# Expert layer of a mixture-of-experts kernel: weights stationary in fixed buffers, h by features, stages two pairs apart, eight pairs a turn

## The chip, the cores and the metric

One core of one Trainium2 chip runs the whole program. The metric is the device time in microseconds (us) of one execution; lower is better. Engines are named as in the profile: PE (TensorE, with PEld for its weight loads), DVE (VectorE), ACT (ScalarE), POOL (GpSimd) and SP (SyncE, which here only issues DMAs).

## The reference, cut to what matters

The program computes a Mamba-2 layer over 8 sequences of 1024 tokens with 128 features, and then a mixture-of-experts layer over the same 8192 tokens. The first part (projections, causal convolution, state scan) is not touched. The second part is, per token x:

```
probs   = softmax(x @ router)            # 8 experts
w, idx  = top_k(probs, 2);  w = softmax(w)
gate    = x @ gating[e];  up = x @ up[e]         # 128 -> 256, for each expert e
h       = silu(gate) * up
out     = sum over the two chosen experts of  w[e] * (h @ down[e])   # 256 -> 128
```

All arithmetic is in float32. The program adds this to the output of the Mamba-2 layer.

## The kernel before, in words

The program has three stages. The first prepares weights, normalizes x, and computes routes and the slot of every (token, expert) pair. The second runs over the 8 sequences (`over_sequences`); beside it, POOL scatters each token's normalized row twice into the DRAM table `slots_d`, which is sorted by expert. The third is the expert layer. It is followed by a short sum: the two partial results of every token are read back from `moe_d`, added, and written out.

In the expert layer the sorted rows are cut into MP = 72 pieces that the code calls pairs. A pair is PS = 256 rows (two tiles of 128 tokens), all of one expert, whose number stands in `eid`. Every engine runs its own program over the 72 pairs by `over_pairs` (L228). It takes a list of stages with lags: in step p an engine runs, in the order of the list, each stage for pair p minus its lag. One turn is R = 4 steps; two turns are written out with constants, a loop runs the turns 2 to 17, and the rest is written out again. Functions given as `beside` run only in the loop, for one token tile each (64 in all): they reload x and add the normalized Mamba-2 output to it (`load_again` L326, `residual` L637 on ACT and L1209 on DVE).

For pair q the work goes through these functions:

- SP, lag 0: `slot_load` (L321) reads 256 rows of 132 floats into `rows`, one of 4 places. It waits until `destination` of pair q-4 is done with that place.
- PE, lag 0: `turn_x` (L828) transposes the two tiles of x into `bank[0]`.
- DVE, lag 0: `x_keep` (L1187) splits the transposed x into `x_hi` and `x_lo`, in the fp32r type; two places each.
- PE, lag 1: `gate_up` (L818) has x stationary and the weights moving: per tile of tokens, three matmuls of 512 columns (hi by hi, hi by lo, lo by hi), whose weights are picked out of `gu_hi` and `gu_lo` by a register with the expert's number. The result has tokens on the partitions: gate in columns 0 to 255 of a bank, up in 256 to 511.
- ACT, lag 1: `silu_pair` (L620), two instructions of 256 columns.
- DVE, lag 1: `hidden` (L1199), two instructions of 256 columns, which multiply silu(gate), up, and the routing weight of the token.
- PE, lag 2: `turn_h` (L834) transposes h, four blocks of 128 by 128, into `bank[6]`; ACT, lag 2: `hidden_keep` (L626) copies them to `ht`.
- DVE, lag 2: `destination` (L1194) copies the 256 target row numbers to `slot_st`, after the scatter of pair q-4 has landed.
- PE, lag 3: `down` (L843) multiplies h by the down weights, four float32 matmuls of 128 columns, which the profile shows as eight records. The bank is one of two (`bank[1]`, `bank[7]`), and it waits until `y_keep` of pair q-2 is done.
- ACT, lag 4: `y_keep` (L630) copies 256 columns to `ym`, one of 4 places.
- POOL: `moe_scatter` (L435) waits for `destination` and `y_keep` of the pair and issues two indirect DMAs (L440), one for each tile.

PE's order in step p is: gate_up of p-1, turn_x of p, turn_h of p-2, down of p-3. ACT's is y_keep of p-4, silu of p-1, hidden_keep of p-2, residual. DVE's is x_keep of p, destination of p-2, hidden of p-1, residual. All buffers and waits are written out by hand; nothing reorders them.

Of the kernel before, what the change touches and what calls it, by code (L numbers as in the profile page):

```python
# [19 lines left out]
F32 = mybir.dt.float32  # L20
# [33 lines left out]
TURN0, TURN1 = 2, MP // R  # L54
# [5 lines left out]
def program(nc, x, ln_w, ln_b, w_in_t, w_dt, conv_w, conv_b, dt_bias, a_log, d_skip, rms_w, w_out_t,  # L60
            router, gate_w, up_w, down_w, out):
    ctx = ExitStack()
    with ctx:
# [3 lines left out]
        def sem(name):  # L67
# [64 lines left out]
        slot_st = sb("slot_st", [P, R, K], I32)  # L132

# [25 lines left out]
        ym = [raw[:, r * 2 * D:(r + 1) * 2 * D] for r in range(R)]  # L159
        ht = [raw[:, (2 * R + u * 4) * P:(2 * R + u * 4 + 4) * P] for u in range(2)]  # L160
# [3 lines left out]
        x_again = [act[:, 3072 + r * D:3072 + (r + 1) * D] for r in range(R)]  # L164
# [11 lines left out]
        ld_slot = [sem(f"ld_slot{i}") for i in range(R)]  # L176
        st_moe = [sem(f"st_moe{i}") for i in range(R)]
        ld_again = [sem(f"ld_again{i}") for i in range(R)]
# [23 lines left out]
        (xt_done, xts_done, gu_done, silu_m, h_done, ht_done, hts_done, id_done, out_done, ym_done) = (  # L202
            sem(n) for n in ("xt_done", "xts_done", "gu_done", "silu_m", "h_done", "ht_done", "hts_done", "id_done",
                             "out_done", "ym_done"))
# [23 lines left out]
        def over_pairs(eng, stages, beside=()):  # L228


            def turn(m, checked):
                for r in range(R):
                    for fn, lag in stages:
                        if not checked or 0 <= m * R + r - lag < MP:
                            fn(m + (r - lag) // R, (r - lag) % R)
                    if not checked:
                        for fn in beside:
                            fn(m - TURN0, r)

            lags = [lag for _, lag in stages]  # L240
            assert (TURN1 - TURN0) * R == NT and 0 <= min(lags) and max(lags) <= R
# [4 lines left out]
            for m in range(TURN1, -(-(MP + max(lags)) // R)):  # L246
                turn(m, True)
# [15 lines left out]
        def _(sp):  # L263
# [56 lines left out]
            def slot_load(m, r):  # L320
                if not is_first(m):  # L321
                    sp.wait_ge(id_done, (m - 1) * R + r + 1)
                sp.dma_start(rows[:, r, :, :], slots_d[bass.ds((m * R + r) * PS, PS), :]
                             .rearrange("(p c) v -> p c v", c=2)).then_inc(ld_slot[r], 16)

            def load_again(m, r):  # L326
                sp.wait_ge(place_free, m * R + r + 1)
                sp.dma_start(x_again[r], x[:, tile_ix(m * R + r), :].rearrange("p a d -> p (a d)"))\
                    .then_inc(ld_again[r], 16)

            sp.sem_inc(place_free, R)
# [935 lines left out]
```

## Time and profile before

| | |
|---|---|
| time, median of 3 runs | 839.11 us (836.97 to 840.18) |
| the profiled execution's own time | 837.94 us |
| its span, first to last instruction | 836.2 us |
| PE busy | 652.2 us (78%) |
| DVE busy | 595.2 us (71%) |
| ACT busy | 462.8 us (55%) |
| POOL busy | 459.6 us (55%) |
| mean granted TensorE clock | 0.939 of 2.4 GHz |

The first stage takes the first 100 us or so, the sequences run to about 528 us, the expert layer from there to about 794 us, and the last sum and the stores to the end. Busy shares are of the whole span; each stage has limits of its own, so the views that follow are cut to the expert layer where a window is named.

### The profile page before, as it was taken

To read this page: it belongs to the slowest core of one execution; us is meant where nothing else is said; L and a number is where in the kernel's file an instruction comes from. 1 tells how busy PE (TensorE), PEld (TensorE's weight loads), DVE (VectorE), ACT (ScalarE), POOL (GpSimd) and SP (SyncE) were. 2 spreads that over 40 slices of the span, in tenths; PEclk is the share of its full clock that TensorE was granted. 3 is DMA by queue.
4 is the path that set the end of the run, shared out by engine and by line. 5 is a ranking of instruction groups with operands and counts; after the bars stand their busy time and mean duration, and the time that the engine had idled before them with its cause. 6 is when DMAs were issued, how large, how long until landed. Compare 5 with 4: busy or idle time off the path is not lost.

```text
span 836.2 us, 15618 instructions
## 1 busy us (share of the span) xinstructions
PE 652.2 (78%) x3782; PEld 536.4 (64%) x3783; DVE 595.2 (71%) x1486; ACT 462.8 (55%) x966; POOL 459.6 (55%) x615
## 2 busy tenths in 40 slices
PE   0794538899999999889989888698888888888400
PEld 0793226677777777667767767587777777777400
DVE  7787978987789788898888898455555555555222
ACT  0451527586676777776878775345555555555300
POOL 3000016666677677777777778155555555555643
PEclk9999999998899899999999999799999999999855
DMA  9950000000000000000000014133333333323099
GB/s 302 275 116 0 27 4 21 21 22 25 22 20 21 24 23 24 21 23 21 24 23 24 21 52 150 42 95 93 90 95 91 94 95 90 95 83 95 18 264 338
DMA packets 72134, 62.51 MB, mean 75 GB/s; under 512 B 9544, under 2 KB 65231, under 8 KB 72112
## 3 DMA queue, kind: packets, MB, share of 16 engines
q1 hardware_dynamic: 63408, 45.19, 20.1%
q0 software_dynamic: 8704, 17.06, 5.9%
q8 instruction: 9, 0.15, 0.1%
q14 instruction: 13, 0.11, 0.0%
HBM read 30.73 MB, written 32.54 MB: 76 GB/s over the span
## 4 chain that ended last, share of the span: by engine, by line
PE 40%; DVE 32%; issue 14%; ACT 5%; POOL 2%; SPq 2%; DMA 2%; DVEq 1%; another core or an unknown queue 1%; ACTq 0%; POOLq 0%
PE bank L824 13%; DVE act L999 10%; PE bank L831 6%; PE bank L850 4%; PE bank L745 3%; PE bank L667 3%; DVE yd_sb L1116 2%; PE bank L839 2%; SPq L341 2%; DVE x_hi L1189 2%; DVE x_lo L1191 2%; PE bank L657 2%; DVE yo_sb L1091 2%; DVE y_sb L1096 2%; DVE stats L874 1%
## 5 line engine op out<-in xcount | busy, mean ns | idle before, releaser
L440 POOL DMA_INDIRECT moe_d<-raw,slot_st x144 | 141.5, 982 | 126.2 <-issue 123.1
L414 POOL DMA_INDIRECT slots_d<-rows,slot_st x128 | 145.4, 1136 | 64.5 <-POOL rows L409 31.2
L999 DVE SCALAR_TENSOR_TENSOR act<-raw,taps,act 128x512 f32<-128x512 f32 x192 | 157.4, 825 | 9.3 <-ACT act L509 7.8
L394 POOL TENSOR_TENSOR xde<-xdt,e_end 128x256 f32<-128x256 f32 x64 | 45.2, 707 | 135.1 <-DVE xdt L1075 133.4
L1189 DVE CAST x_hi<-bank 128x256 fp32r<-128x256 f32 x72 | 30.6, 425 | 101.3 <-PE bank L831 91.4
L745 PE MATMUL bank<-xdt,m_sb 128*128 128x64 f32 x512 | 74.5, 291 | 34.9 <-DVE y_sb L1096 28.3
L745 PEld LDWEIGHTS bank<-xdt,m_sb 128*128 128x128 f32 x512 | 66.2, 202 | 39.4 <-DVE y_sb L1096 31.5
L824 PE MATMUL bank<-xw_hi,x_hi 128*128 x144 | 64.0, 444 | 28.6 <-DVE x_lo L1191 28.6
L850 PE MATMUL bank<-act,raw 128*128 x576 | 76.2, 275 | 0.2 <-ACT raw L635 0.2
L635 ACT ACTIVATE raw<-bank 128x256 f32<-128x256 f32 x72 | 28.2, 392 | 86.9 <-remote 80.2
L850 PEld LDWEIGHTS bank<-act,raw 128*128 128x128 f32 x576 | 70.0, 192 | 0.5 <-issue 0.4
L623 ACT ACTIVATE l_sb<-bank 128x256 f32<-128x256 f32 x144 | 47.3, 382 | 36.5 <-PE bank L824 36.4
L1203 DVE SCALAR_TENSOR_TENSOR m_sb<-l_sb,rows,bank 128x256 f32<-128x256 f32 x144 | 62.3, 475 | 1.1 <-issue 1.1
L502 ACT ACTIVATE raw<-bank,proj_b 128x512 f32<-128x512 f32 x64 | 44.1, 689 | 32.6 <-PE bank L712 30.8
L1075 DVE TENSOR_TENSOR xdt<-bank,dts 128x256 f32<-128x256 f32 x64 | 26.6, 416 | 49.5 <-PE bank L733 49.5
L568 ACT ACTIVATE sq<-yg 128x256 f32<-128x256 f32 x64 | 26.3, 410 | 60.9 <-DVE yg L1126 60.7
L824 PE MATMUL bank<-xw_lo,x_hi 128*128 x144 | 57.4, 398 | 0.0
L824 PE MATMUL bank<-xw_hi,x_lo 128*128 x144 | 57.3, 398 | 0.0
L824 PEld LDWEIGHTS bank<-xw_hi,x_hi 128*128 128x128 f32 x144 | 27.3, 190 | 40.4 <-issue 35.7
L509 ACT ACTIVATE act<-raw,cols,taps 128x512 f32<-128x512 f32 x64 | 52.0, 812 | 1.7
L712 PE MATMUL bank<-xw_hi,w_hi 128*128 (+1 forms) x96 | 48.5, 506 | 5.5 <-ACT raw L502 3.2
L529 ACT ACTIVATE l_sb<-bank 128x512 f32<-128x512 f32 x64 | 38.3, 599 | 21.9 <-PE bank L723 21.8
(231 smaller groups left out, 1738.2 us busy)
## 6 DMA issues: line engine op xcount, KB each, us to landing
slots_d<-rows SPq DMA_DIRECT2D x8, 1188.0 KB, 13.5
rows<-slots_d SPq DMA_DIRECT2D x72, 132.0 KB
act<-moe_d SPq DMA_DIRECT2D x12, 512.0 KB, 7.3
x_sb<-in_x SPq DMA_DIRECT2D x8, 512.0 KB, 6.5
act<-in_x SPq DMA_DIRECT2D x64, 64.0 KB
out<-x_sb SPq DMA_DIRECT2D x8, 512.0 KB, 7.3
moe_d<-raw,slot_st POOLq DMA_INDIRECT x144
slots_d<-rows,slot_st POOLq DMA_INDIRECT x128
```

The costliest lines, as they stand in the source:

```text
L414: nc.gpsimd.indirect_dma_start(out=slots_d, out_offset=bass.IndirectOffsetOnAxis(ap=slot_st[:, r, c:c + 1], axis=0), in_=rows[:, r, c, :], ...
L440: nc.gpsimd.indirect_dma_start(out=moe_d, out_offset=bass.IndirectOffsetOnAxis(ap=slot_st[:, r, c:c + 1], axis=0), in_=ym[r][:, c * D:(c + ...
L509: A(group_act(par)[:, t, :], proj[:, t, HALO:], ACT.Identity, bias=cb_c[:, t:t + 1], scale=taps[:, t, HALO:]).then_inc(tap0_done, 1)
L623: a = A(l_sb[:, r % 2, c * F:(c + 1) * F], bank[2 + 2 * (r % 2) + c][:, 0:F], ACT.Silu)
L712: m = mm(bank[0][:, :], w[:, c], v[:, bass.ds(b * SW + PADW + half * GT, GT)], start=(a == 0), stop=(a == 2))
L745: mm(bank[5][:, h * HD:(h + 1) * HD], m_sb[:, u, h * P:(h + 1) * P], xdt[:, u, h * HD:(h + 1) * HD], start=True, stop=True)
L824: gu = mm(bank[2 + 2 * (r % 2) + c][:, :], xs[:, r % 2, c * P:(c + 1) * P], w[:, bass.ds(ex * (2 * F), 2 * F)], start=(a == 0), stop=(a == 2))
L831: tp = nc.tensor.transpose(bank[0][:, c * P:(c + 1) * P], rows[:, r, c, 0:D], ident[:, :])
L850: o = mm(bank[1 + 6 * (r % 2)][:, c * D:(c + 1) * D], ht[r % 2][:, (2 * c + f) * P:(2 * c + f + 1) * P], dn_sb[:, bass.ds(ex * (2 * D) + f ...
L999: V.scalar_tensor_tensor(out=group_act(par)[:, t, :], in0=proj[:, t, k:k + GT], scalar=taps[:, t, k:k + 1], in1=group_act(par)[:, t, :], o ...
L1189: V.tensor_copy(x_hi[:, r % 2, :], bank[0][:, 0:PS]).then_inc(xhi_done, 1)
L1203: h = V.scalar_tensor_tensor(out=m_sb[:, r % 2, c * F:(c + 1) * F], in0=l_sb[:, r % 2, c * F:(c + 1) * F], scalar=rows[:, r, c, D + 1:D + ...
```

## The change

The experts' gate and up weights, split in a high and a low part, are kept together in `gu` (in `xw_lo`), 1024 floats a partition for each expert. SP gets a new stage, `expert_load`: for every pair it reads the expert's number into a register and copies that expert's 128 x 1024 floats (512 KB) from SBUF to one of NW = 4 fixed buffers `gu_w`. `gate_up` no longer reads the number: its weights come from `gu_w` and are now the stationary operand, x (256 tokens) moves, and the result has features on the partitions, so that h needs no transposes. `turn_h` and `hidden_keep` go. There are 12 matmuls of 256 columns where there were 6 of 512. `silu_pair` becomes one instruction of 512 columns, `hidden` one multiplication of 512 columns without the routing weight. The routing weight is applied by `y_keep`, now two instructions of 128 columns with a scale per partition, which `destination` copies to `weight_m` in an added small instruction. `y_keep` waits for `destination` too.

The lags grow: gate_up 1 to 2, silu and hidden 1 to 2, down 3 to 4, destination 2 to 4, y_keep 4 to 5. A turn has U = 8 steps, two are written out ahead of the loop and one behind it, and rows, slots, ym, x_again and their semaphores have 8 places. `turn_x` alternates between bank 0 and bank 6. The work beside the pairs starts one turn earlier, in the written-out turn 1.

```diff
+U = 8
+TURN0, TURN1 = 2, MP // U
+NW = 4
...
+        ym = [raw[:, r * 2 * D:(r + 1) * 2 * D] for r in range(U)]
+        ht = [act[:, 4096 + i * 2 * PS:4096 + (i + 1) * 2 * PS] for i in range(NW)]
-        gu_hi, gu_lo = xw_hi[:, 0:E * 2 * F], xw_lo[:, 0:E * 2 * F]
+        gu = xw_lo[:, 0:E * 4 * F].rearrange("p (e s n) -> p e s n", e=E, s=2)
+        rows_m = xw_hi[:, 0:U * K * ROW].bitcast(F32).rearrange("p (r c v) -> p r c v", r=U, c=K)
+        gu_w = [xw_hi[:, 4096 + i * 4 * F:4096 + (i + 1) * 4 * F] for i in range(NW)]
...
+                    if not isinstance(m, int) or TURN0 - 1 <= m < TURN1:
                         for fn in beside:
+                            fn(m - TURN0 + 1, r)
...
             def slot_load(m, r):
                 if not is_first(m):
+                    sp.wait_ge(id_done, (m - 1) * U + r + 1)
+                sp.dma_start(rows_m[:, r, :, :], slots_d[bass.ds((m * U + r) * PS, PS), :]
...
+            def expert_load(m, r):
+                if is_first(m) and r < 1:
+                    sp.wait_ge(gu_lo_done, 1)
+                    sp.wait_ge(eid_done, 1)
+                if not (is_first(m) and r < NW):
+                    sp.wait_ge(gu_done, m * U + r - NW + 1)
+                ex = sp.value_load(eid[0:1, bass.ds(m * U + r, 1)], min_val=0, max_val=E - 1)
+                sp.dma_start(gu_w[r % NW].bitcast(F32), xw_lo[:, bass.ds(ex * (4 * F), 4 * F)].bitcast(F32))\
+                    .then_inc(ld_gu[r % NW], 16)
...
-            over_pairs(sp, [(slot_load, 0)], [load_again])
+            over_pairs(sp, [(slot_load, 0), (expert_load, 2)], [load_again])
...
             def silu_pair(m, r):
-                for c in range(2):
-                    a = A(l_sb[:, r % 2, c * F:(c + 1) * F], bank[2 + 2 * (r % 2) + c][:, 0:F], ACT.Silu)
+                A(l_sb[:, r % 2, :], bank[2 + 2 * (r % 2)][:, :], ACT.Silu).then_inc(silu_m, 1)
+            def y_keep(m, r):
+                act_e.wait_ge(id_done, m * U + r + 1)
+                act_e.wait_ge(out_done, m * U + r + 1)
                 for c in range(2):
+                    y = A(ym[r][:, c * D:(c + 1) * D], bank[1 + 6 * (r % 2)][:, c * D:(c + 1) * D], ACT.Copy,
+                          scale=weight_m[:, r, c:c + 1])
+                y.then_inc(ym_done, 1)
...
-            over_pairs(act_e, [(y_keep, 4), (silu_pair, 1), (hidden_keep, 2)], [residual])
+            over_pairs(act_e, [(y_keep, 5), (silu_pair, 2)], [residual])
...
             def gate_up(m, r):
-                ex = expert(m, r)
-                pe.wait_ge(xts_done, m * R + r + 1)
+                pe.wait_ge(ld_gu[r % NW], 16 * (m * (U // NW) + r // NW + 1))
+                pe.wait_ge(xts_done, m * U + r + 1)
+                if not (is_first(m) and r < 2):
+                    pe.wait_ge(h_done, m * U + r - 1)
                 for c in range(2):
-                    for a, (xs, w) in enumerate(((x_hi, gu_hi), (x_hi, gu_lo), (x_lo, gu_hi))):
-                        gu = mm(bank[2 + 2 * (r % 2) + c][:, :], xs[:, r % 2, c * P:(c + 1) * P],
-                                w[:, bass.ds(ex * (2 * F), 2 * F)], start=(a == 0), stop=(a == 2))
+                    for f in range(2):
+                        for a, (part, xs) in enumerate(((0, x_hi), (0, x_lo), (1, x_hi))):
+                            o = part * 2 * F + c * F + f * P
+                            g = mm(bank[2 + 2 * (r % 2) + c][:, f * PS:(f + 1) * PS], gu_w[r % NW][:, o:o + P],
+                                   xs[:, r % 2, :], start=(a == 0), stop=(a == 2))
...
-            over_pairs(pe, [(gate_up, 1), (turn_x, 0), (turn_h, 2), (down, 3)])
+            over_pairs(pe, [(gate_up, 2), (turn_x, 0), (down, 4)])
...
+            def hidden(m, r):
+                dve.wait_ge(silu_m, m * U + r + 1)
+                V.tensor_tensor(ht[r % NW], l_sb[:, r % 2, :], bank[3 + 2 * (r % 2)][:, :], ALU.mult)\
+                    .then_inc(h_done, 1)
             def destination(m, r):
                 if not is_first(m):
                     dve.wait_ge(st_moe[r], 16 * 2 * m)
+                V.tensor_copy(weight_m[:, r, :], rows_m[:, r, :, D + 1])
+                V.tensor_copy(slot_m[:, r, :], rows_m[:, r, :, D]).then_inc(id_done, 1)
...
-            over_pairs(dve, [(x_keep, 0), (destination, 2), (hidden, 1)], [residual])
+            over_pairs(dve, [(x_keep, 0), (hidden, 2), (destination, 4)], [residual])
```

## Rows read from the trace of the kernel before

**Rows 1.** Stretches: A:B, length, PE, PEld, DVE, ACT, POOL busy, PEclk, DMA share, GB/s.

```profile
560.00:740.00 180.00, 160.90 (x1035) 138.96 (x1033) 103.76 (x311) 95.86 (x260) 101.09 (x104) 1.00 0.32 93
...
3.00:11.00 8.00, 0.00 (x0) 0.00 (x0) 6.56 (x34) 0.00 (x0) 4.24 (x14) 1.00 1.02 417
797.00:817.00 20.00, 0.00 (x0) 0.00 (x0) 4.90 (x4) 0.00 (x0) 11.10 (x5) 0.50 1.19 294
```

**Rows 2.** Groups by form, 560 to 740 us: busy us, mean ns | idle before.

```profile
L440 POOL DMA_INDIRECT moe_d<-raw,slot_st x104 | 102.2, 982 | 79.2 <-issue 79.2
...
L1203 DVE SCALAR_TENSOR_TENSOR m_sb<-l_sb,rows,bank 128x256 f32<-128x256 f32 x104 | 45.0, 475 | 0.0
...
L628 ACT ACTIVATE raw<-bank 128x512 f32<-128x512 f32 x52 | 31.6, 607 | 0.0
...
L642 ACT ACTIVATE act<-act,tok 128x128 f32<-128x128 f32 x52 | 26.0, 499 | 0.0
...
L1189 DVE CAST x_hi<-bank 128x256 fp32r<-128x256 f32 x52 | 22.1, 425 | 71.9 <-PE bank L831 66.9 <-issue 5.0
...
L824 PEld LDWEIGHTS bank<-xw_hi,x_hi 128*128 128x128 f32 x103 | 19.3, 188 | 27.7 <-issue 23.9
...
L1214 DVE SCALAR_TENSOR_TENSOR x_sb<-x_sb,tok,act 128x128 f32 x51 | 17.8, 349 | 3.2
```

**Rows 3.** Timeline, 599 to 607 us: start, duration, engine, line, operation [idle before].

```profile
599.97 0.49 PE L824 MATMUL bank<-xw_hi,x_hi 128*128 x1 [0.66 <-DVE x_lo L1191]
...
602.13 1.06 PE L850 MATMUL bank<-act,raw 128*128 x8
...
602.94 0.47 PE L824 MATMUL bank<-xw_hi,x_hi 128*128 x1
...
603.90 0.98 POOL L440 DMA_INDIRECT moe_d<-raw,slot_st  x1 [0.30 <-issue]
...
604.42 0.38 PE L831 MATMUL bank<-ident,rows 128*128 128x128 f32 x2
...
604.63 0.60 PE L839 MATMUL bank<-ident,m_sb 128*128 128x128 f32 x4
...
605.07 1.06 PE L850 MATMUL bank<-act,raw 128*128 x8
605.74 0.38 ACT L635 ACTIVATE raw<-bank 128x256 f32<-128x256 f32 x1 [2.43 <-remote]
605.86 0.42 DVE L1189 CAST x_hi<-bank 128x256 fp32r<-128x256 f32 x1 [1.97 <-PE bank L831]
...
606.89 0.49 PE L824 MATMUL bank<-xw_hi,x_hi 128*128 x1 [0.76 <-DVE x_lo L1191]
606.96 0.98 POOL L440 DMA_INDIRECT moe_d<-raw,slot_st  x1 [2.08 <-issue]
```

**Rows 4.** Timeline, 783 to 796 us: the last pairs and the first load behind them.

```profile
783.82 1.43 PE L850 MATMUL bank<-act,raw 128*128 x10
...
785.38 0.98 POOL L440 DMA_INDIRECT moe_d<-raw,slot_st  x1 [0.30 <-issue]
787.54 0.66 ACT L635 ACTIVATE raw<-bank 128x256 f32<-128x256 f32 x2 [3.68 <-remote]
...
792.63 0.98 POOL L440 DMA_INDIRECT moe_d<-raw,slot_st  x1 [0.31 <-issue]
```

**Rows 5.** Chain that ended last, its pieces in time: start, length, what.

```profile
531.96 2.92 PE bank L824 x6
...
746.51 3.43 another core or an unknown queue
```

**Rows 6.** Timeline, 544 us: the first scatter of the stage.

```profile
544.13 0.99 POOL L440 DMA_INDIRECT moe_d<-raw,slot_st  x1 [18.12 <-issue]
```

**Rows 7.** Lines 816 and 328, 560 to 740 us: count, duration ns least/median/most.

```profile
L816 PEldq TENSOR_LOAD <-eid x103: 296/302/316, 560.1 to 737.5; - x103
...
L328 SPq DMA_DIRECT2D act<-in_x x51: 4/333/717, 562.4 to 736.8; - x51
```

More of the change, by code:

```diff
@@ L175, in program @@
         scat = [sem(f"scat{i}") for i in range(R)]
-        ld_slot = [sem(f"ld_slot{i}") for i in range(R)]
-        st_moe = [sem(f"st_moe{i}") for i in range(R)]
-        ld_again = [sem(f"ld_again{i}") for i in range(R)]
+        ld_slot = [sem(f"ld_slot{i}") for i in range(U)]
+        ld_gu = [sem(f"ld_gu{i}") for i in range(NW)]
+        st_moe = [sem(f"st_moe{i}") for i in range(U)]
+        ld_again = [sem(f"ld_again{i}") for i in range(U)]
         ld_sum = [sem(f"ld_sum{i}") for i in range(8)]
@@ L231, in turn @@
             def turn(m, checked):
-                for r in range(R):
+                for r in range(U):
                     for fn, lag in stages:
-                        if not checked or 0 <= m * R + r - lag < MP:
-                            fn(m + (r - lag) // R, (r - lag) % R)
-                    if not checked:
+                        if not checked or 0 <= m * U + r - lag < MP:
+                            fn(m + (r - lag) // U, (r - lag) % U)
+                    if not isinstance(m, int) or TURN0 - 1 <= m < TURN1:
                         for fn in beside:
-                            fn(m - TURN0, r)
+                            fn(m - TURN0 + 1, r)
             lags = [lag for _, lag in stages]
-            assert (TURN1 - TURN0) * R == NT and 0 <= min(lags) and max(lags) <= R
+            assert (TURN1 - TURN0 + 1) * U == NT and 0 <= min(lags) and max(lags) <= U
             for m in range(TURN0):
@@ L245, in over_pairs @@
                 turn(m, False)
-            for m in range(TURN1, -(-(MP + max(lags)) // R)):
+            for m in range(TURN1, -(-(MP + max(lags)) // U)):
                 turn(m, True)
@@ L620, in silu_pair @@
             def silu_pair(m, r):
[L621 to L635 removed]
+                act_e.wait_ge(gu_done, m * U + r + 1)
+                A(l_sb[:, r % 2, :], bank[2 + 2 * (r % 2)][:, :], ACT.Silu).then_inc(silu_m, 1)
+            def y_keep(m, r):
+                act_e.wait_ge(id_done, m * U + r + 1)
+                act_e.wait_ge(out_done, m * U + r + 1)
+                for c in range(2):
+                    y = A(ym[r][:, c * D:(c + 1) * D], bank[1 + 6 * (r % 2)][:, c * D:(c + 1) * D], ACT.Copy,
+                          scale=weight_m[:, r, c:c + 1])
+                y.then_inc(ym_done, 1)
             def residual(m, r):
@@ L830, in turn_x @@
                 for c in range(2):
[L831 removed]
+                    tp = nc.tensor.transpose(bank[6 * (r % 2)][:, c * P:(c + 1) * P], rows_m[:, r, c, 0:D], ident[:, :])
                 tp.then_inc(xt_done, 1)
[L834 to L841 removed]
             def down(m, r):
[L844 to L845 removed]
+                ex = pe.value_load(eid[0:1, bass.ds(m * U + r, 1)], min_val=0, max_val=E - 1)
+                pe.wait_ge(h_done, m * U + r + 1)
                 if not (is_first(m) and r < 2):
[L847 removed]
+                    pe.wait_ge(ym_done, m * U + r - 1)
                 for c in range(2):
                     for f in range(2):
[L850 removed]
+                        o = mm(bank[1 + 6 * (r % 2)][:, c * D:(c + 1) * D],
+                               ht[r % NW][:, f * PS + c * P:f * PS + (c + 1) * P],
                                dn_sb[:, bass.ds(ex * (2 * D) + f * D, D)], start=(f == 0), stop=(f == 1))
                 o.then_inc(out_done, 1)
[L854 removed]
+            over_pairs(pe, [(gate_up, 2), (turn_x, 0), (down, 4)])
         @block.vector
```

89 lines of the change are left out of this document (27 added, 62 removed).

## The prediction, made before the changed kernel ran

> **What bounds the kernel now.** I read the stretches first. From 560 to 740 us PE is busy 160.9 of 180 us at full granted clock (2.4 GHz), while DVE, ACT and POOL are busy 96 to 104 us and the DMA engines 0.32 of the time [rows 1]. 52 pairs pass in it, so a pair takes 180 / 52 = 3.46 us; over the whole stage it is (792.63 - 544.13 - 1.29) / 71 = 3.48 us from the first scatter to that of the last pair [rows 4, 6]. The timeline then shows that steps differ. One step runs from 599.97 to 602.94, 2.97 us, and PE never waits in it. The next runs from 602.94 to 606.89, 3.95 us, with 0.76 us of waiting for x_lo at its end [rows 3]. Two pairs take 6.92 us, so PE's own work (2 x 2.97 = 5.94) is 0.98 us short of the period.
>
> The 0.98 us come from a late signal. The down matmuls end at 602.13 + 1.06 = 603.19, but y_keep, which waits for them, starts at 605.74. turn_x ends at 604.80, but x_keep starts at 605.86 [rows 3]. POOL has no gap but its usual 0.30 us within a burst of four scatters, each 0.98 + 0.30 = 1.28 us apart; the fourth ends at 604.88, 0.86 us before y_keep starts. At the end of the stage PE's last down ends at 785.25 with nothing behind it, and y_keep starts at 787.54, 1.17 us after a scatter that ended at 786.37 [rows 4]. So PE's completions reach the other engines late while POOL works off its queue and waits for the next pair. No row says why. The period is then POOL's: four scatters less the last gap (4 x 1.28 - 0.30 = 4.82), 0.86 to y_keep, 0.38 for it, 0.84 until the next scatter: 6.90 against the 6.92 seen.
>
> The short lag lets this cost PE time: x_keep and x_lo (2 x 0.42) must fit beside turn_h and down of one step, so a late turn_x signal stops PE at once.
>
> **The change part by part.**
>
> PE. Removed: turn_h, from 604.63 to 605.07, 0.44 us a pair [rows 3]. turn_x keeps 0.21 (604.42 to 604.63), down keeps 0.81 (602.13 to 602.94) [rows 3]. gate_up now takes 599.97 to 601.48, that is 2.97 - 0.21 - 0.44 - 0.81 = 1.51 us, for six matmuls of 512 columns. The new one moves as many columns (12 x 256), but with 12 weight loads instead of six. Nearest row for a matmul that brings a load of 128 x 128 and streams 256 column passes: a float32 down matmul, eight of them in 1.06 us, the last of which is itself 0.28, so 0.78 / 7 = 0.111 us each [rows 3]. 12 x 0.111 + 0.10 for the first = 1.43 us. The upper end is each load paid in full: 0.188 us [rows 2] x 12 = 2.26 us. I take 1.43, because down sustains 0.111 us though its loads too are far longer than that. PE's step: 1.43 + 0.21 + 0.81 = 2.45 us (upper end 3.28).
>
> The load of 0.188 us does not limit down's pace; the Trainium skill (TensorE: Matmul & The Clock Gate, "LDWEIGHTS (loading the stationary operand)") puts a load at P / 1.2 ns, 107 ns for 128 columns, shorter than the record and in line with the 0.111 us pitch. By that rule 12 loads are 1.28 us and gate_up stays near 1.4 us; by the recorded length it would be 2.26 us, which is rival C.
>
> POOL. Unchanged: two scatters a pair, 2 x (0.982 + 0.30) = 2.56 us [rows 2, 3]. POOL becomes the longest engine.
>
> ACT. hidden_keep goes (0.607 [rows 2]). silu becomes one instruction of 512 columns, like that copy 0.61. y_keep becomes two, each between half and all of 0.38, so 0.4 to 0.76, I take 0.5; residual 0.50 [rows 2, 3]. Sum 1.6, at most 1.9: hidden beside PE.
>
> DVE. x_keep 0.85, hidden between 0.475 and 2 x 0.475, I take 0.75, residual 0.35 [rows 2]. destination is now two small copies. No row of this list has them; I bound them by residual, 0.35 each. Sum 2.2 to 2.85, likely 2.3: beside PE. The late parts are no longer on the path. x_lo is ready 1.64 (end of turn_x) + 0.85 = 2.5 us into a step and is needed two steps on, at 2 x 2.56 = 5.1; h, behind it on DVE, is ready at 3.25 and is needed at 5.1 for the bank. The reserve of 1.9 us or more exceeds the 0.98 lost now.
>
> SP and the DMA engines. This is what the change adds. SP issues a third DMA in each step and reads a register ahead of it. The read takes 0.302 us on PE [rows 7], and an issue is 0.33 long, at most 0.72 [rows 7]. With 0.2 to 0.3 us of waits and registers around each, a step is 3 x 0.58 + 0.55 = 2.3 us, at worst 3 x 0.9 + 0.55 = 3.3. The next slot load is queued behind the expert load, which waits for gate_up of four pairs before. With 8 places the rows arrive well ahead, so this wait is hidden.
>
> The DMA engines now work 0.32 x 3.46 = 1.11 us a pair [rows 1]. The expert load is 524 KB in packets of 4 KB. No row copies SBUF to SBUF. Bounds: 417 GB/s, loads of x in packets of the same size [rows 1], 1.26 us; and twice that time, if source and destination share what limits it, 2.51 us. I take 1.26, since all traffic of large packets in the trace runs at that rate. Sum 2.37 us a pair, 0.93 of the time of a pair at POOL's pace. It is issued when gate_up of four pairs before ends, 4 x 2.56 - 1.43 = 8.8 us ahead of its use.
>
> For SBUF to SBUF only the skill has a price: the Trainium skill (DMA: Bandwidth & Descriptors, "Where 436 GB/s comes from") lets the fabric's 435 GB/s bind such a copy. By it the load is an estimated 1.2 us.
>
> Start. gate_up of pair 0 now starts at 531.96 on a half clock and takes 2.92 us with what follows; the first scatter starts at 544.13 [rows 5, 6]. The expert load comes third in SP's order and is wanted about then, so gate_up starts at about 532.4. Then follow 2.8 (half clock), two steps of gate_up and turn_x (1.66 each), down 0.81, y_keep and its signals 0.7, and 1.2 to the scatter: 541.2. turn_x of the first pairs no longer waits behind gate_up. I take 541.5.
>
> End. From the last scatter's end (793.61) to the end of the span are 42.6 us, unchanged [rows 4]. Leaving the loop costs 3.43 us now [rows 5]; I put 7 us for it and for the longer written-out code together with the few times that POOL runs dry.
>
> Sum: 541.5 + 72 x 2.56 (184.3) + 7 - 0.3 + 42.6 = 775.1 us of span. The profiled execution's time is 1.74 us over its span (837.94 - 836.2) and the median 1.17 us above that, so **778 us**, 61 us less than before.
>
> **The rivals.**
>
> A, the transfers or SP set the pace. The three DMAs share the engines with POOL's scatters, and 0.93 of their time leaves little for the uneven arrival of 512 KB blocks; or SP's issues stretch to the long end. At 3.0 us a pair: 541.5 + 216 + 7 + 42.3 + 2.9 = 810 us. For it: both sums lie close to POOL's. Against: four buffers deep.
>
> B, the late signal stays the clock. The period of 6.90 us above holds no PE work at all. With y_keep 0.1 to 0.4 longer it is 3.5 to 3.6 us a pair, and the time 541.5 + 72 x 3.5 + 42.3 + 2.9 = 839 us: no change. For it: rows 4, where PE has nothing to do and is still heard late. Against: it comes when POOL waits, and a PE at 2.45 us keeps ahead of a POOL at 2.56, so that POOL hardly waits.
>
> C, the weight loads set gate_up's pace: PE 3.28 us a pair, some 541.5 + 236 + 7 + 42.3 + 2.9 = 830 us, 1.1% faster.
>
> D, the other side: slower. The copy from SBUF to SBUF runs at half rate or less. At 2.51 us it makes 3.62 us a pair with the other traffic, and 541.5 + 261 + 7 + 42.3 + 2.9 = 855 us. It decides from a load of 3.48 - 1.11 = 2.37 us, below 221 GB/s; from there the transfers alone exceed today's period. For it: no row shows both ends in SBUF. Against: the read and write side are both met by every other transfer at 417 GB/s, one at a time.
>
> **How the numbers follow.** Forecast 0.56, A 0.19, B 0.07, C 0.08, D 0.10. The forecast's own range is 771 to 795 (no 7 us at the low end, 2.7 us a pair at the high end). The range that holds 8 in 10 runs from 769 to 822, through A up to 3.15 us a pair. Faster by over 0.5%, about what a measurement of this kernel can tell from no change: the forecast, A and C, 0.83; within 0.5% B, 0.07; slower D, 0.10.
>
> **What would show it.** Right: scatters 1.28 us apart through bursts far longer than four; PE waiting for POOL's side or for nothing, with gate_up 1.4 us long and no gap for x_lo; expert loads landing within 9 us of their issue; first scatter near 541.5. Wrong: PE waiting at gate_up for the expert load (A or D, by DMA share over 0.95), y_keep starting 0.9 us after a burst every two pairs (B), or first-to-last gate_up matmuls over 2.2 us (C).

## The result and the profile after

| | before | after |
|---|---|---|
| time, median (lowest to highest) of 10 runs each | 836.66 us (830.39 to 840.18) | 862.09 us (855.6 to 868.32) |
| ratio after / before, 95% interval | | 1.0316 (1.0272 to 1.0359) |
| profiled execution's own time, span | 837.94, 836.2 us | 859.91, 857.9 us |
| mean granted TensorE clock | 0.939 | 0.912 |

The kernel became 3.2% slower; 778 us was forecast, and the range ended at 822. The stretches ahead of the first scatter and behind the last came out as forecast: the first scatter starts at 543.42 us (541.5 forecast), and from the last one's end (813.80 + 0.98) to the end of the span are 43.1 us (42.6). Nearly all of the miss lies between them: 271.4 us for 72 pairs, where 191 were forecast.

The same stretch as [rows 1], and the groups of it that answer to [rows 2]:

```profile
560.00:740.00 180.00, 140.64 (x1010) 131.95 (x1008) 83.52 (x270) 69.50 (x181) 91.84 (x93) 0.92 0.63 214
```

```profile
L456 POOL DMA_INDIRECT moe_d<-raw,slot_m x93 | 91.8, 988 | 87.3 <-ACT raw L646 61.9 <-issue 24.1 <-DVE slot_m L1211 1.2
...
L838 PE MATMUL bank<-x_hi,xw_hi 128*128 128x256 f32 x368 | 84.5, 312 | 23.8 <-DMA xw_hi<-xw_lo 14.9 <-DVE act L1204 7.1 <-issue 1.7
...
L1196 DVE CAST x_hi<-bank 128x256 fp32r<-128x256 f32 x45 | 19.0, 422 | 87.5 <-remote 54.9 <-PE bank L845 26.4 <-issue 6.2
```

No engine is full: POOL, the new bound by forecast, is busy half the time. 93 scatters in 180 us are 3.87 us a pair (3.46 before). PE works 140.6 us and the DMA engines 0.63 of the time. The waits that grew are POOL's for y_keep and DVE's for PE's transpose. The timeline of one cycle (start, duration, engine, line, operation, idle before) shows what they are:

```profile
616.24 0.98 POOL L456 DMA_INDIRECT moe_d<-raw,slot_m  x1 [4.47 <-ACT raw L646]
...
617.43 0.60 PE L845 MATMUL bank<-ident,xw_hi 128*128 128x128 f32 x2
...
618.07 0.42 DVE L1196 CAST x_hi<-bank 128x256 fp32r<-128x256 f32 x1 [1.06 <-issue]
...
619.54 0.26 DVE L1211 CAST slot_m<-xw_hi 128x2 int32<-128x2 f32 x1
...
619.83 0.62 ACT L646 ACTIVATE raw<-bank,weight_m 128x128 f32<-128x128 f32 x2 [1.19 <-DVE slot_m L1211]
...
620.07 0.28 PE L838 MATMUL bank<-x_hi,xw_hi 128*128 128x256 f32 x1
...
620.19 0.38 PE L845 MATMUL bank<-ident,xw_hi 128*128 128x128 f32 x2
...
622.60 0.28 PE L838 MATMUL bank<-x_hi,xw_hi 128*128 128x256 f32 x1
622.62 0.72 SPq L340 DMA_DIRECT2D xw_hi<-xw_lo  x1
622.68 0.98 POOL L456 DMA_INDIRECT moe_d<-raw,slot_m  x1 [0.31 <-issue]
623.38 0.31 PE L845 MATMUL bank<-ident,xw_hi 128*128 128x128 f32 x1 [0.51 <-issue]
624.07 0.71 SPq L345 DMA_DIRECT2D act<-in_x  x1
624.82 0.27 PE L845 MATMUL bank<-ident,xw_hi 128*128 128x128 f32 x1 [1.12 <-issue]
...
624.95 0.60 ACT L639 ACTIVATE l_sb<-bank 128x512 f32<-128x512 f32 x1 [4.50 <-remote]
625.00 0.42 DVE L1196 CAST x_hi<-bank 128x256 fp32r<-128x256 f32 x1 [5.04 <-remote]
625.45 0.48 ACT L655 ACTIVATE act<-act,tok 128x128 f32<-128x128 f32 x1
...
625.94 0.50 SPq L340 DMA_DIRECT2D xw_hi<-xw_lo  x1
...
626.46 0.16 DVE L1211 CAST slot_m<-xw_hi 128x2 int32<-128x2 f32 x1
...
626.66 0.62 ACT L646 ACTIVATE raw<-bank,weight_m 128x128 f32<-128x128 f32 x2 [0.73 <-DVE slot_m L1211]
...
628.12 0.98 POOL L456 DMA_INDIRECT moe_d<-raw,slot_m  x1 [4.46 <-ACT raw L646]
```

From the first row on six scatters follow one another 0.30 us apart (a run of scatters, from here on), then come 4.46 us without one; the cycle is 628.12 - 616.24 = 11.88 us for three pairs. The transpose of 620.19 is done by 620.57, but x_keep starts at 625.00, 1.34 us after the run has ended (622.68 + 0.98 = 623.66). The gate_up whose last matmul starts at 620.07 is heard by silu at 624.95. Around the run's last scatter PE's and SP's own instructions drag too: the two matmuls of turn_x start 1.44 us apart (both together took 0.21 before [rows 3]), and SP's issues last 0.72 and 0.71 us, afterwards 0.50 and 0.44.

Not everything in a run is late. The transposes of 617.43 end 1.79 us into it, at 618.03, and x_keep starts at 618.07. And DVE's small copy of 619.54, 3.3 us into the run, is heard by ACT's y_keep at once, at 619.83. The kernel before does the same: its run began at 600.04, and x_keep starts 0.04 us behind the transposes of 601.48, while those of 604.42 wait until the run has ended [rows 3].

```profile
601.48 0.38 PE L831 MATMUL bank<-ident,rows 128*128 128x128 f32 x2
...
601.90 0.42 DVE L1189 CAST x_hi<-bank 128x256 fp32r<-128x256 f32 x1 [0.73 <-PE bank L831]
```

From 560 to 740 us of the kernel before this alternates without exception: 26 pairs whose transposes end some 1.8 us into a run are heard 0.04 us later, and 26 whose transposes end at the run's fourth scatter or up to 0.1 us behind it are heard 1.0 to 1.1 us after the run's end. So in these rows PE's results pass during the first two scatters of a run and are held later on; the hold begins somewhere between 1.8 and 3.1 us into the run (the down matmuls that end at 603.19 are held). The changed kernel has a few exceptions both ways.

So the pace is 2.56 + (gap - 0.30) / n, with n pairs in a run of scatters and the gap behind it. Before: 2.56 + (2.08 - 0.30) / 2 = 3.45 [rows 3]. After: 2.56 + (4.46 - 0.30) / 3 = 3.95; other runs are of four scatters, and the mean is 3.87. Runs got longer, but the gap more than doubled. It consists of 1.29 us to silu (0.86 to y_keep before), 0.98 in which ACT works off silu and residual, which stand ahead of the next y_keep in its order, 0.73 in which y_keep waits for DVE's `destination`, queued behind x_keep and hidden, 0.62 for y_keep in two instructions (0.38 before), and 0.84 as before: 4.46.

PE's clock falls as well. In the chain that ended last (start, length, what), twelve matmuls of gate_up take 1.42 us early in the stage and 2.90 us after a wait. The granted clock of these two stretches is 1.00 and 0.50, that is 2.4 and 1.2 GHz. What this costs no run isolates.

```profile
547.20 1.42 PE bank L838 x12
...
583.14 6.12 another core or an unknown queue
...
590.91 2.90 PE bank L838 x12
```

### The profile page after: what moved, and what is told of

It is laid out like the page before. It is cut to its first block, busy times and chain, and to the rows that moved or that the text cites. A ratio compares the mean times of both kernels' runs of the same rounds, so it can differ in the third digit from the quotient of the medians.

```text
span 857.9 us, 15618 instructions
## 1 busy us (share of the span) xinstructions
PE 648.1 (76%) x3926; PEld 550.5 (64%) x3927; DVE 584.4 (68%) x1486; ACT 438.9 (51%) x894; POOL 457.7 (53%) x615
## 4 chain that ended last, share of the span: by engine, by line
DVE 27%; PE 20%; issue 19%; SPq 13%; ACT 8%; another core or an unknown queue 5%; DMA 3%; POOL 2%; DVEq 1%; ACTq 1%; POOLq 0%
DVE act L1005 8%; SPq L339 3%; SPq L329 3%; PE bank L838 3%; PE bank L680 3%; PE bank L758 3%; SPq L340 2%; SPq L345 2%; SPq L357 2%; PE bank L670 2%; DVE yd_sb L1122 2%; PE bank L761 1%; DVE yo_sb L1097 1%; DVE stats L880 1%
## 5 line engine op out<-in xcount | busy, mean ns | idle before, releaser
L456 POOL DMA_INDIRECT moe_d<-raw,slot_m x144 | 142.2, 987 | 146.6 <-ACT raw L646 88.0
L838 PE MATMUL bank<-x_hi,xw_hi 128*128 128x256 f32 x576 | 131.7, 311 | 35.4 <-DMA xw_hi<-xw_lo 22.5
L838 PEld LDWEIGHTS bank<-x_hi,xw_hi 128*128 128x128 f32 x576 | 102.7, 207 | 42.9 <-issue 19.7
L855 PE MATMUL bank<-act 128*128 x576 | 85.6, 290 | 20.3 <-issue 16.4
L855 PEld LDWEIGHTS bank<-act 128*128 128x128 f32 x576 | 77.8, 205 | 25.3 <-issue 25.0
L639 ACT ACTIVATE l_sb<-bank 128x512 f32<-128x512 f32 x72 | 43.0, 597 | 95.0 <-remote 60.1
L838 PE MATMUL bank<-x_lo,xw_hi 128*128 128x256 f32 x288 | 86.2, 299 | 0.0
L646 ACT ACTIVATE raw<-bank,weight_m 128x128 f32<-128x128 f32 x144 | 44.8, 363 | 74.0 <-DVE slot_m L1211 33.1
L838 PEld LDWEIGHTS bank<-x_lo,xw_hi 128*128 128x128 f32 x288 | 59.9, 208 | 0.0
L1204 DVE TENSOR_TENSOR act<-l_sb,bank 128x512 f32<-128x512 f32 x72 | 49.1, 682 | 8.6 <-issue 3.4
L545 ACT ACTIVATE l_sb<-bank 128x512 f32<-128x512 f32 x64 | 38.3, 598 | 21.3 <-PE bank L736 21.1
```

Source lines behind the costliest of these rows:

```text
L456: nc.gpsimd.indirect_dma_start(out=moe_d, out_offset=bass.IndirectOffsetOnAxis(ap=slot_m[:, r, c:c + 1], axis=0), in_=ym[r][:, c * D:(c + ...
L646: y = A(ym[r][:, c * D:(c + 1) * D], bank[1 + 6 * (r % 2)][:, c * D:(c + 1) * D], ACT.Copy, scale=weight_m[:, r, c:c + 1])
L838: g = mm(bank[2 + 2 * (r % 2) + c][:, f * PS:(f + 1) * PS], gu_w[r % NW][:, o:o + P], xs[:, r % 2, :], start=(a == 0), stop=(a == 2))
L855: o = mm(bank[1 + 6 * (r % 2)][:, c * D:(c + 1) * D], ht[r % NW][:, f * PS + c * P:f * PS + (c + 1) * P], dn_sb[:, bass.ds(ex * (2 * D) + ...
L1204: V.tensor_tensor(ht[r % NW], l_sb[:, r % 2, :], bank[3 + 2 * (r % 2)][:, :], ALU.mult)\
```

## The experiments

Every time stands beside runs of the kernel before on the same chip, whose medians were 839.8 (runs 1 to 4), 842.7 (5 to 8), 840.6 (9 to 12), 841.2 (13 to 16) and 839.1 us (17, 18). The pace is the length of 560 to 740 us (560 to 700 for the last two) by the pairs whose scatters lie in it, to about 0.04 us. A single run has no interval. Runs 1, 2, 15 and 17 leave out the choice of an expert's weights for most pairs, and runs 5, 13, 17 and 18 the rows' places.

| run | kernel | time, us | ratio to before (95%) | us a pair |
|---|---|---|---|---|
| 1 | after, few expert loads | 856.42 | single run | 3.71 |
| 2 | after, loads of 64 KB | 855.98 | single run | 3.75 |
| 3 | after, loads issued by ACT | 862.53 | 1.0276 (1.0183 to 1.037) | 3.91 |
| 4 | after's order, tokens stationary | 844.09 | 1.0069 (1.003 to 1.0108) | 3.60 |
| 5 | after, plain stores | 795.18 | single run | 3.00 |
| 6 | after, gap 0.70 us | 847.92 | single run | 3.83 |
| 7 | run 4, gap 0.70 us | 838.41 | 0.9943 (0.9906 to 0.9981) | 3.50 |
| 8 | before, gap 0.70 us | 841.08 | 0.9976 (0.9938 to 1.0015) | 3.53 |
| 9 | after, gap 0.96 us | 827.01 | 0.9821 (0.9784 to 0.9857) | 3.43 |
| 10 | run 4, gap 0.96 us | 822.14 | 0.9752 (0.9705 to 0.9798) | 3.21 |
| 11 | before, gap 0.96 us | 818.83 | 0.975 (0.9709 to 0.9791) | 3.21 |
| 12 | after, gap 1.17 us | 837.39 | single run | 3.40 |
| 13 | before, plain stores | 796.95 | single run | 2.98 |
| 14 | after, stages one pair apart | 853.03 | 1.013 (1.0058 to 1.0202) | 3.75 |
| 15 | run 9, few expert loads | 815.17 | single run | 3.21 |
| 16 | before, gap 0.79 us | 833.76 | 0.9913 (0.9873 to 0.9953) | 3.53 |
| 17 | run 5, few expert loads | 764.37 | single run | 2.55 |
| 18 | run 5, loads issued by ACT | 775.27 | single run | 2.69 |

**Runs 1 to 4: is it the expert load?** My first theory was SP, which the chain of waits showed without a pause in places; the rival was the load's bytes.

```diff
-                if not (is_first(m) and r < NW):
-                    sp.wait_ge(gu_done, m * U + r - NW + 1)
+                if not (is_first(m) and r < NW):
+                    return                                  # run 1; gate_up waits for loads of pairs 0 to 3
...
-                sp.dma_start(gu_w[r % NW].bitcast(F32), xw_lo[:, bass.ds(ex * (4 * F), 4 * F)]...)
+                sp.dma_start(gu_w[r % NW][:, 0:w].bitcast(F32), xw_lo[:, bass.ds(ex * (4 * F), w)]...)   # run 2
...
-            over_pairs(act_e, [(y_keep, 5), (silu_pair, 2)], [residual])
+            over_pairs(act_e, [(expert_load, 0), (y_keep, 5), (silu_pair, 2)], [residual])               # run 3
```

> The changed kernel with the expert load issued for the first four pairs alone; later pairs multiply by whatever stands in the four buffers, so the part left out is the choice of the expert's gate and up weights after pair 3. Everything else is as changed. Theory SP (the five instructions of the load on SP, each slow while POOL works off scatters back to back, make SP the bound at 3.9 us a pair): SP keeps two transfers a pair, the bound passes to PE (2.5 us) or POOL (2.6 us), the stage runs at 2.6 to 3.0 us a pair and the kernel takes 780 to 805 us. Rival bytes (the 512 KB of each load fill the DMA engines): the same 780 to 805 us. Rival late signals (PE's completions are seen late whenever POOL has a run of scatters, and this sets the cycle as before): 3.4 to 3.5 us a pair, 830 to 840 us.

> The changed kernel with every instruction of the expert load kept on SP, but after pair 3 each load moves 128 of the 1024 values of a partition (64 KB in place of 512 KB), so most of the expert's gate and up weights are those of an earlier pair. Theory SP: SP's work is the same, so the pace stays near 3.9 us a pair, and the time is 850 to 865 us. Rival bytes: as without loads, 780 to 805 us. Anything between is the share of each.

> The changed kernel with the whole expert load (wait, register read, transfer) issued from ACT's queue, just ahead of y_keep of each step, and not from SP's; same bytes, same output. Theory SP: SP is free; ACT carries 1.9 us of activations a pair and some 0.7 to 1.2 us of issue, so PE, POOL or ACT set the pace at 2.7 to 3.2 us and the kernel takes 785 to 820 us. If ACT's own register instructions are slow in the same phases as SP's were, 830 to 870 us. Rival bytes: the transfers are the same, so 855 to 865 us.

Both theories fell at once: without loads the kernel still takes 856 us, and moving them changes nothing. The third number, 830 to 840 us for late signals, was missed too. Run 1's trace gave the next theory, for there x_keep waited for up to 5.8 us and in most such cases started only after a run of six scatters.

In run 4 the product form of the kernel before goes into the changed order: turn_h at lag 3 on PE, hidden_keep at lag 3 on ACT, silu and hidden in halves.

```diff
-            over_pairs(pe, [(gate_up, 2), (turn_x, 0), (down, 4)])
+            over_pairs(pe, [(gate_up, 2), (turn_x, 0), (turn_h, 3), (down, 4)])
```

> The changed kernel's order (stages two pairs apart, eight pairs a turn, four buffers of ht, sum of rows at step 5) with the gate and up product of the kernel before: tokens stationary, the expert's weights read in place by a register, h turned by PE and copied by ACT at lag 3, no expert load. Theory SP: SP has two transfers a pair, PE needs 2.97 us of work a pair (the unpaced step of the kernel before), so the stage runs at 3.0 to 3.1 us and the kernel takes 800 to 815 us, faster than before. Rival late signals: the wait for PE's late completions comes back whatever the lags, 3.4 to 3.5 us a pair, 830 to 840 us. Rival bytes says nothing on the size here, but no load is left, so it also allows 800 to 815 us.

At 844 us, the forecast of 800 to 815 was wrong too: a longer order by itself gains nothing. The 830 to 840 us expected of the rival were missed by 4.

**Run 5: take the indirect scatters away.**

```diff
-                    nc.gpsimd.indirect_dma_start(
-                        out=moe_d, out_offset=bass.IndirectOffsetOnAxis(ap=slot_m[:, r, c:c + 1], axis=0),
-                        in_=ym[r][:, c * D:(c + 1) * D], ...).then_inc(st_moe[r], 16)
+                    turn = 0 if is_first(m) else m - 1
+                    nc.gpsimd.dma_start(moe_d[bass.ds((turn * U + r) * PS + c * P, P), :],
+                                        ym[r][:, c * D:(c + 1) * D]).then_inc(st_moe[r], 16)
```

> The changed kernel with each of the two scatters of a pair replaced by a plain transfer of the same 64 KB from POOL's queue to 128 successive rows, so the rows' places are left out; the counts, waits and bytes stay. The runs before showed that neither the expert load's bytes nor its instructions on SP set the pace (856 us without loads), while PE's completions reach DVE and ACT only when a run of scatters has ended (six back to back in the run without loads, 7.7 us, x_keep idle 3.7 us). Theory bursts (while POOL works off indirect scatters back to back, PE's and SP's signals are held up; a longer order lets longer runs gather): without indirect scatters nothing is late and the stage runs at PE's or SP's own pace, 2.5 to 3.1 us a pair, 770 to 805 us. Rival (the signals are late for another reason, and POOL's runs are only its backlog): 3.8 to 4.0 us a pair again, 850 to 862 us.

As the theory of held signals had it: 795 us, and x_keep starts 0.03 us behind its transposes, as two pieces of its chain show:

```profile
620.20 0.23 PE bank L843 x2
...
620.46 0.44 DVE x_hi L1194
```

Run 5 changes two things at once, though. A plain store takes POOL 0.54 us where a scatter took 0.98, and the stores come two by two, with a pause of 1.86 us (median) and never under 1.0 us between. What plain stores without a pause would do, no run shows.

**Runs 6 to 8: a gap in POOL's scatters.** One more POOL instruction after each pair, for nothing but the pause, with a wait for the one of the pair before:

```diff
+                if not (is_first(m) and r < 1):
+                    pool.wait_ge(spaced, m * U + r)
+                    pool.sem_inc(scatters, 1)
+                nc.gpsimd.memset(xde[:, :, :].rearrange("p a n -> p (a n)")[:, 0:512], 0.0).then_inc(spaced, 1)
```

> The changed kernel with one more POOL instruction after the two scatters of each pair, a memset of 128x512 (by the memsets at the start some 0.5 us), on a buffer that is free by then. Theory bursts, if any other POOL work between scatters lets the signals through: runs of at most two scatters, POOL needs 2.6 + 0.5 = 3.1 us a pair and sets the pace, 72 pairs cost 220 us in place of 280 us, 800 to 820 us: the kernel gets faster by more work. If a gap of 0.5 us is too short: 860 to 900 us, since the 0.5 us comes on top of every pair. Rival (backlog only): 862 us or somewhat more.

> The kernel of the fourth run (tokens stationary in the changed order, 844 us) with the same memset after each pair's scatters. Theory bursts with a gap that is long enough: POOL at 3.1 us and PE at 2.97 us a pair, 800 to 820 us. Gap too short, or rival backlog: 844 to 880 us.

> The kernel before with the same memset after each pair's scatters. Its runs are four scatters, 6.92 us for two pairs. Theory bursts with a gap that is long enough: runs of two, the pace goes to 3.0 to 3.2 us a pair, 805 to 825 us. Gap too short, or rival backlog (PE's work is what gates): 837 to 870 us.

Runs 6 and 7 came out between the two numbers expected, faster than without a gap (848 against 862 us, measured beside different runs of the kernel before, and 838 against 844), and run 8 shows no difference from the kernel before, though POOL does 72 x 0.55 = 40 us more in each. Run 6's timeline shows why it was too little; POOL's rows, with the engines that wait:

```profile
638.66 0.98 POOL L457 DMA_INDIRECT moe_d<-raw,slot_m  x1 [0.31 <-issue]
639.63 0.55 POOL L464 MEMSET xde<- 128x512 f32 x1
640.35 0.98 POOL L457 DMA_INDIRECT moe_d<-raw,slot_m  x1 [0.17 <-issue]
641.64 0.98 POOL L457 DMA_INDIRECT moe_d<-raw,slot_m  x1 [0.30 <-issue]
642.61 0.55 POOL L464 MEMSET xde<- 128x512 f32 x1
643.48 0.42 DVE L1201 CAST x_hi<-bank 128x256 fp32r<-128x256 f32 x1 [5.78 <-remote]
```

The pause of 0.70 us (639.64 to 640.35) lets nothing through; x_keep runs 0.86 us after the last scatter's end (642.62).

**Runs 9 to 12: a longer gap.** A second memset, of 256 columns (runs 9 to 11) or 512 (run 12).

> The changed kernel with two memsets (128x512 and 128x256) after each pair's scatters, so that 1.0 to 1.1 us lies between one pair's last scatter and the next pair's first. In the runs before, held signals arrive 0.6 to 1.1 us after the last scatter of a run has ended, and a gap of 0.70 us (one memset) let none through. Theory bursts, read from those rows: a gap of 1.05 us ends nearly every run after one pair, a signal is at most 3.2 us late, stages two pairs apart stand that, and POOL sets the pace at 2.27 + 1.05 = 3.3 us a pair: 820 to 832 us, 14 to 28 us below the run with one memset although POOL works more. If what helped there was only less of a backlog, every further memset costs its own 0.3 us a pair: 850 to 875 us.

> Tokens stationary in the changed order (844 us without, 838 us with one memset) with the two memsets. Theory bursts: 3.3 us a pair, above PE's 2.97, 822 to 834 us. Rival: 845 to 860 us.

> The kernel before (841 us with one memset) with the two memsets. Its stages lie one pair apart, so a signal 3.2 us late stops PE in nearly every step. Theory bursts: at 3.3 us a pair if the lateness can be borne, 825 to 835 us; since its order gives little room, more likely 3.4 to 3.7 us a pair, 835 to 860 us.

> The changed kernel with two memsets of 128x512, a gap of 1.3 us. Theory bursts: every run ends after one pair, POOL at 3.6 us a pair sets the pace, 842 to 852 us, some 20 us above the gap of 1.05 us and no signal over 3.3 us late. Rival: above 860 us.

The gap of 0.96 us turns all three kernels into faster ones than the one before, by 1.8 to 2.5%, with more instructions and nothing taken away. Between runs 8 and 11 only the second memset and its wait differ, so it is the length of the pause that counts. Run 11, the kernel before with two memsets a pair, is the fastest that keeps the computation. No run of scatters in it is longer than one pair, and the transposes (612.32 at their end) reach x_keep at 612.61, 0.68 us after the run's end:

```profile
610.95 0.98 POOL L441 DMA_INDIRECT moe_d<-raw,slot_st  x1 [0.30 <-issue]
...
611.92 0.55 POOL L448 MEMSET xde<- 128x512 f32 x1
611.94 0.38 PE L837 MATMUL bank<-ident,rows 128*128 128x128 f32 x2
...
612.39 0.33 POOL L449 MEMSET y_sb<- 128x256 f32 x1
...
612.61 0.42 DVE L1195 CAST x_hi<-bank 128x256 fp32r<-128x256 f32 x1 [1.08 <-PE bank L837]
...
612.89 0.98 POOL L441 DMA_INDIRECT moe_d<-raw,slot_st  x1 [0.17 <-POOL y_sb L449]
...
616.11 0.98 POOL L441 DMA_INDIRECT moe_d<-raw,slot_st  x1 [0.17 <-POOL y_sb L449]
```

POOL sets the pace there: 616.11 - 612.89 = 3.22 us. My expectation for run 11 leaned the wrong way (835 to 860 us more likely). With 1.17 us (run 12) the changed kernel is slower than with 0.96, as expected, though by less than I put (842 to 852 us). The table's window hides it; from the second scatter of the stage to the last the pace is 3.44 us a pair in run 12 and 3.39 in run 9.

**Runs 13 to 16: what the change is worth with and without the holds.** Run 13 is run 5's edit on the kernel before; run 15 joins runs 1 and 9; run 16 has memsets of 512 and 64 columns. Run 14:

```diff
-            over_pairs(pe, [(gate_up, 2), (turn_x, 0), (down, 4)])
+            over_pairs(pe, [(gate_up, 1), (turn_x, 0), (down, 2)])
...
-            over_pairs(sp, [(slot_load, 0), (expert_load, 2)], [load_again])
+            over_pairs(sp, [(slot_load, 0), (expert_load, 1)], [load_again])
...
-            over_pairs(act_e, [(y_keep, 5), (silu_pair, 2)], [residual])
+            over_pairs(act_e, [(y_keep, 3), (silu_pair, 1)], [residual])
...
-            over_pairs(dve, [(x_keep, 0), (hidden, 2), (destination, 4)], [residual])
+            over_pairs(dve, [(x_keep, 0), (hidden, 1), (destination, 2)], [residual])
```

> The kernel before with both scatters of a pair replaced by plain transfers of the same bytes to successive rows, as in the fifth run, so the rows' places are left out. Theory bursts: no signal is late, PE's own work of 2.97 us a pair sets the pace (the step of 2.97 in the rows of before) and the kernel takes 790 to 805 us; against the changed kernel's 795 us this says what the change is worth where nothing is held up. If the short PE step of the prediction (2.45 us against 2.97) were real there, the changed kernel would be 25 to 35 us ahead, which needs 820 to 830 us here. Rival (the kernel before is paced by something else than held signals): 835 to 840 us.

> The changed kernel with its stages one pair apart again (gate and up 1, down 2, sum of rows to POOL at 3 on ACT, destination 2, expert load 1); all the rest as changed. Theory order (stages two apart let more pairs gather in front of POOL, so runs of six or eight scatters with longer holds): runs shrink to four scatters, 3.4 to 3.6 us a pair, 830 to 845 us. Rival (the new product form with its twelve weight loads and its expert load suffers more from each hold, whatever the order): 855 to 870 us.

> The changed kernel with the gap of 1 us after each pair (827 us) and the expert load for the first four pairs alone, so the choice of weights after pair 3 is left out. Theory: with the holds short, the late arrival of the load (14 us of PE's waits in 140 us) is what still makes runs of two pairs; without it POOL's 3.23 us a pair holds throughout, 812 to 820 us. Rival (the load costs nothing here either): 825 to 830 us.

> The kernel before with memsets of 128x512 and 128x64 after each pair's scatters, a gap of 0.80 to 0.85 us between the known 0.70 (none let through, 841 us) and 0.96 (all let through 0.61 to 0.73 us after the run's end, 819 us). If the gap needs only to outlast the 0.73 us: POOL at 2.27 + 0.83 = 3.10 us a pair, 805 to 815 us. If it needs 0.1 to 0.2 us more than that: holds return in part, 820 to 840 us.

Run 13: 797 us against 795 for the changed kernel, so with nothing held up the change as built gains nothing that single runs could show. Run 14: 853 us, between the two theories; the lags account for 9 of the 25 us by the times, and for 16 if each time is taken by the kernel before beside it (1.013 against 1.032). Its runs are mostly of four scatters, as before, but the gap behind them is 2.5 to 2.8 us in place of 2.1. In the cycle below y_keep starts 1.05 us after the run's end, with nothing ahead of it on ACT and no wait for `destination`:

```profile
615.43 0.98 POOL L456 DMA_INDIRECT moe_d<-raw,slot_m  x1 [0.30 <-issue]
...
617.46 0.63 ACT L646 ACTIVATE raw<-bank,weight_m 128x128 f32<-128x128 f32 x2 [3.60 <-PE bank L855]
...
618.92 0.98 POOL L456 DMA_INDIRECT moe_d<-raw,slot_m  x1 [2.51 <-issue]
```

Run 15: 815 us, one run; once holds are short, the load costs about 12 us (827 in run 9). Run 16: a gap of 0.79 us lets signals through in some cycles only.

**Runs 17 and 18: where the short PE step went.** Run 17 joins runs 5 and 1, run 18 joins 5 and 3.

> The changed kernel with plain transfers in place of the scatters and the expert load for the first four pairs alone: the rows' places and, after pair 3, the choice of weights are left out. With plain transfers and all loads the stage ran at 3.00 us a pair, SP without a pause between its instructions and PE idle 0.15 to 0.24 us ahead of each pair's gate_up; the kernel before ran at 3.0 us too. If the load (its issue or its bytes) set that 3.00, PE's own step is left, 2.6 to 2.8 us a pair, 770 to 785 us. If PE's step or the chain turn_x, x_keep, gate_up sets it, 793 to 797 us again.

> The changed kernel with plain transfers in place of the scatters (rows' places left out) and every expert load issued from ACT's queue in place of SP's. If SP's step (0.56 + 0.48 + 0.15 + 0.49 + 0.44 us and small ones, 3.0 in all) is what set 3.00 us, the time falls towards that of the run with few loads, 770 to 788 us. If the bytes set it (282 GB/s, DMA share 0.82), or ACT with 1.9 us of work and some 1.1 us of issue, it stays at 792 to 805 us.

PE's own step appears in run 17, at 764 us. Its gate_up starts:

```profile
619.90 0.37 PE L837 MATMUL bank<-x_hi,xw_hi 128*128 128x256 f32 x1
...
622.43 0.37 PE L837 MATMUL bank<-x_hi,xw_hi 128*128 128x256 f32 x1
...
624.96 0.37 PE L837 MATMUL bank<-x_hi,xw_hi 128*128 128x256 f32 x1
```

Run 18 moves the same bytes as run 5 and is 20 us faster, so SP's step was what made 3.00 us in run 5, and not the bytes; the DMA share then rises to 0.95. SP's issues in run 5, first, and the stretch 600 to 640 us of run 18, second:

```profile
621.20 0.49 SPq L340 DMA_DIRECT2D xw_hi<-xw_lo  x1
621.89 0.44 SPq L345 DMA_DIRECT2D act<-in_x  x1
622.53 0.56 SPq L329 DMA_DIRECT2D xw_hi<-slots_d  x1
624.17 0.50 SPq L340 DMA_DIRECT2D xw_hi<-xw_lo  x1
```

```profile
600.00:640.00 40.00, 39.80 (x333) 38.65 (x332) 28.34 (x92) 22.61 (x60) 16.17 (x31) 1.00 0.95 322
```

## Why the prediction was wrong

**The step that failed** is the sentence against rival B: the late signal "comes when POOL waits, and a PE at 2.45 us keeps ahead of a POOL at 2.56, so that POOL hardly waits". With it fell the main term of the sum, 72 x 2.56 us and 7 more: 191 us forecast, 271.4 measured. It is the other way round. PE's signals are held from about the end of a run's second scatter on and arrive 0.6 to 1.5 us after the run's end. A POOL that never pauses therefore starves its own source: no stage sees PE's newest results, the queue in front of POOL runs dry, and only then do they arrive. Runs 9 to 11 show that the spacing of the scatters does it, for a pause of 0.96 us makes each kernel faster; run 5 agrees, and runs 1 and 3 exclude the load as the cause. Why the chip behaves so, no run says. B had the right clock but was priced with a gap longer by y_keep alone and two pairs a run, 839 us.

The trace that the prediction read shows the hold's start as well, and the prediction passed over it: "late while POOL works off its queue" fits the transposes of 604.42, but not those of 601.48, in the same run.

**The reserve of two pairs** (1.9 us or more) was counted against the loss of 0.98 us a cycle, not against the length of a hold. The hold grows with the run, and the transpose of 620.19 was heard 4.4 us late. Run 4 shows that the longer order alone wins nothing (844 us), run 14 that it costs 9 to 16 us in the changed kernel. The rest of the 25 us no run divides further.

**The added wait.** The prediction did not price that y_keep now waits for `destination`, which DVE reaches last in its step, behind two functions that wait for others. The timeline puts 0.73 us of the 4.46 us gap there, 0.73 / 3 = 0.24 us a pair of the pace's growth of 0.41. The 0.98 us for silu and residual, which the longer lags put ahead of y_keep at the hold's end, are as much a part of it. No run undoes the wait alone, so its price is read and not shown.

**PE's step**: predicted 2.45, measured 2.53 (run 17), with twelve matmuls in 1.50 us (619.90 to 621.40) against 1.43. Rival C is out: the record of a load's length is no cost.

**SP's step**: 2.3 predicted, at worst 3.3; measured 3.0 in run 5, where the register read takes 0.48 us (median) and not 0.30. This was rival A's second half, and in run 13 against run 5 it eats all of PE's gain. Run 18, where ACT issues the load and no indirect scatter is left, took 775 us. That this is near the forecast of 778 is chance: its scatter term, 2.56 us a pair, belongs to scatters that run 18 does not have.

**The transfers**: run 17 works the DMA engines 0.44 of 2.53 us, run 18 0.95 of 2.69 us; the difference, 1.44 us, is the expert load, 1.26 predicted. Rival D (2.51) is out: in the changed kernel the share is only 0.63.

**Start and end** were right within 2 us and 0.5 us.

**The ranges** do not follow from their own terms. With 2.7 us a pair the forecast's upper end is 541.5 + 194.4 + 7 + 42.3 + 2.9 = 788 us and not 795, and 3.15 us a pair gives 820.5 and not 822.

## What to carry to other kernels

If an engine's results are seen late, ask what the late ones have in common, and which ones are not late, before giving the pipeline more slack: slack does not help against a hold that grows with the backlog, and more backlog makes the hold longer. A saturated engine can be worse than one with pauses; here 0.88 us of useless work a pair made the kernel before 2.5% faster. And when limits lie within 20% of each other (SP 3.0, PE 2.5, POOL 2.6 us), count every instruction of the engine with the least work, the register read too.

## What the runs showed of the hardware

- When POOL's indirect scatters follow one another 0.30 us apart, PE's completions are heard at once during the first two (in the kernel before after 0.04 us, 1.8 us into a run), and later ones mostly only when the run has ended: 0.64 to 0.77 us after it in run 11, whose runs are of two, 1.0 to 1.1 in the kernel before, whose runs are of four, and up to 1.5 in the changed kernel. PE's and SP's instructions take up to 0.7 us each meanwhile. A pause of 0.70 us lets almost nothing through, 0.79 some, 0.96 nearly all. Plain stores from the same queue, two at a time with at least 0.85 us between the pairs (runs 5 and 13), hold nothing.
- The holds reach PE and SP, not DVE: in the changed kernel DVE's small copies beside the scatters take 0.18 us on average, and the one of 619.54 is heard by ACT at once. The Trainium skill (SBUF — State Buffer, "Who interferes with whom") has DVE and GpSimd lock each other out of a shared pair of ports and says that PE and ACT never wait for anyone there. If so, the holds have another way; which, no run shows.
- The lock between DVE and GpSimd seems to show with the memsets: in run 15 DVE's copy of two columns lasts until the memsets end at 613.01, and such copies take 1.44 us on average, against 0.18 in the changed kernel. So a filler instruction on POOL isn't free for DVE. The record starts before the first memset, so its start does not tell when the copy held the ports.

```profile
611.60 1.43 DVE L1217 COPY weight_m<-xw_hi 128x2 f32<-128x2 f32 x1
...
612.21 0.55 POOL L464 MEMSET xde<- 128x512 f32 x1
612.68 0.33 POOL L465 MEMSET y_sb<- 128x256 f32 x1
```
